# Ternary weights by rounding in the mantissa on ScalarE and a clip on VectorE, and new orders of work on all engines

## The diff under test

The ternary weight is made in another way. VectorE takes the reciprocal of the mean, ScalarE multiplies by it and adds 1.5 * 2^23 in place, so that the float32 sum is rounded to a whole number. VectorE clips to one below and one above that constant, and ScalarE subtracts it. This goes in two halves of 128x1024. The four comparisons on GpSimd and the four on VectorE are gone, and with them the shared buffer and a wait of VectorE for the finished weights ahead of batch 1's softmax. Besides this, the order of instructions is changed on GpSimd, ScalarE, TensorE and VectorE; the order of the loads and stores that SyncE issues is not.

```diff
--- before.py
+++ after.py
...
+ROUND = 1.5 * 2.0 ** 23
...
@@ -94,7 +95,7 @@
         theta_b, phi_b, g_b = cols[:, 0:1], cols[:, 1:2], cols[:, 2:3]
         out_b, scale_c, beta_c = cols[:, 3:5], cols[:, 5:9], cols[:, 9:13]
         thr = sb("thr", [P, 3])
-        above, below, abs_sum = thr[:, 0:1], thr[:, 1:2], thr[:, 2:3]
+        inverse, mean_q, abs_sum = thr[:, 0:1], thr[:, 1:2], thr[:, 2:3]
 
 
         def batch(b):
...
@@ -355,13 +356,6 @@
                 pool.wait_ge(bias_done, 1)
                 pool.tensor_tensor(B[b].fin[:, s, :], B[b].x[:, s, :], bias, ALU.add).then_inc(done[b].fin, 1)
 
-            def is_below(k):
-
-                pool.wait_ge(thr_done, 2)
-                if k:
-                    pool.wait_ge(q_done, k)
-                pool.tensor_scalar(below_w[:, :], raw_q[:, k, :], below, None, ALU.is_lt).then_inc(compared, 1)
-
             def beta_rows(k):
 
                 pool.wait_ge(cols_here, 16)
...
@@ -376,62 +370,58 @@
 
             constants()
             eps_records(0)
+            rstd_first(0)
             eps_records(1)
-            rstd_first(0)
             rstd_first(1)
             rstd(1, LN1)
             forget_blocks(0, 2)
+            forget_blocks(0, 3)
+            forget_blocks(0, 4)
             w_low(R, 0)
-            forget_blocks(0, 3)
-            w_low(R, 1)
-            forget_blocks(0, 4)
             forget_blocks(0, 5)
             forget_blocks(0, 6)
+            theta_weights_low()
+            forget_blocks(0, 7)
             beta_rows(0)
-            forget_blocks(0, 7)
+            w_low(R, 1)
+            forget_pairs(1, 0)
             w_low(O, 0)
-            theta_weights_low()
-            w_low(O, 1)
-            forget_pairs(1, 0)
             forget_pairs(1, 1)
             forget_blocks(1, 2)
+            beta_rows(1)
+            beta_rows(2)
+            forget_blocks(1, 3)
             ctx_low(0)
-            forget_blocks(1, 3)
-            beta_rows(1)
+            beta_rows(3)
             forget_blocks(1, 4)
             forget_blocks(1, 5)
             forget_blocks(1, 6)
-            beta_rows(2)
-            beta_rows(3)
             forget_blocks(1, 7)
             sum_tiles(0)
+            w_low(O, 1)
             rh_low(0, 0)
             ctx_low(1)
             rh_low(0, 1)
             m_rstd(0)
-            beta_low()
             sum_tiles(1)
-            ctx_plus(0, 0)
             rstd(0, LN2)
             m_rstd(1)
-            is_below(0)
             theta_low(0)
+            ctx_plus(0, 0)
+            beta_low()
             rstd(1, LN2)
             ctx_plus(1, 0)
             theta_low(1)
-            is_below(1)
             ctx_plus(1, 1)
             ctx_plus(0, 1)
-            is_below(2)
-            is_below(3)
             t_rstd(0)
             t_rstd(1)
             fin_sum(0, 0)
             rstd(0, LN3)
             fin_sum(0, 1)
             fin_sum(1, 0)
+            fin_sum(1, 1)
             rstd(1, LN3)
-            fin_sum(1, 1)
 
         @block.scalar
         def _(act):
...
@@ -451,6 +441,18 @@
 
                 act.wait_ge(q_here, 16)
                 act.activation(flat(wq[:, :, :]), flat(raw_q[:, :, :]), ACT.Abs, accum_out=abs_sum).then_inc(abs_done, 1)
+
+            def rounding(half):
+
+                act.wait_ge(thr_done, 2)
+                part = flat(raw_q[:, 2 * half:2 * half + 2, :])
+                act.activation(part, part, ACT.Copy, bias=ROUND, scale=inverse).then_inc(rounded, 1)
+
+            def ternary(half):
+
+                act.wait_ge(clipped, half + 1)
+                cut = slice(2 * half, 2 * half + 2)
+                act.activation(flat(wq[:, cut, :]), flat(raw_q[:, cut, :]), ACT.Copy, bias=-ROUND).then_inc(q_done, 2)
 
             def xt_high(b, part):
                 act.wait_ge(done[b].xt_mm, part + 1)
...
-            forget(1, 1)
-            candidate(1, 1)
             square_h(0, 0)
             read_gate(0, 0)
             square_h(0, 1)
+            sum_abs()
             read_gate(0, 1)
             rh_high(0, 0)
-            sum_abs()
             rh_high(0, 1)
             read_gate(1, 0)
             read_gate(1, 1)
-            beta_high()
-            theta_out(0)
             square_h(1, 0)
             square_h(1, 1)
+            beta_high()
             rh_high(1, 0)
             rh_high(1, 1)
+            theta_out(0)
+            rounding(0)
+            rounding(1)
             phi_out(0)
-            theta_out(1)
+            ternary(0)
             g_out(0)
             exp(0, 0)
+            theta_out(1)
+            ternary(1)
             exp(0, 1)
             exp(0, 2)
             phi_out(1)
+            scale_prob(0, 0)
             exp(0, 3)
-            scale_prob(0, 0)
+            g_out(1)
             scale_prob(0, 2)
-            g_out(1)
+            exp(1, 0)
             pt_copy(0, 0)
-            exp(1, 0)
             exp(1, 1)
             pt_copy(0, 1)
             pt_copy(0, 2)
             exp(1, 2)
             pt_copy(0, 3)
+            scale_prob(1, 0)
             exp(1, 3)
-            scale_prob(1, 0)
             scale_prob(1, 2)
             pt_copy(1, 0)
             pt_copy(1, 1)
             pt_copy(1, 2)
             pt_copy(1, 3)
+            square_z(0, 0)
             z_high(0, 0)
-            square_z(0, 0)
             square_z(0, 1)
             z_high(0, 1)
+            square_z(1, 0)
             z_high(1, 0)
-            square_z(1, 0)
             square_z(1, 1)
             z_high(1, 1)
...
@@ -919,40 +925,40 @@
             r_gate(1, 0)
             r_gate(1, 1)
             r_gate(1, 2)
+            theta(0)
             r_gate(1, 3)
             sum_squares(0)
-            theta(0)
             mix_upper(0, 1)
+            mean_abs()
             mix_upper(0, 0)
-            mean_abs()
             mix_lower(0, 0)
             mix_lower(0, 1)
             mix_upper(1, 0)
+            mix_upper(1, 1)
             sum_squares(1)
-            mix_upper(1, 1)
             mix_lower(1, 0)
             mix_lower(1, 1)
-            theta(1)
             phi(0)
             values(0)
             score_upper(0, 0)
+            score_lower(0, 0)
+            theta(1)
+            score_upper(0, 2)
             score_upper(0, 1)
-            score_lower(0, 0)
             score_lower(0, 1)
-            score_upper(0, 2)
             score_upper(0, 3)
             score_lower(0, 2)
+            score_lower(0, 3)
             phi(1)
-            score_lower(0, 3)
             values(1)
             score_upper(1, 0)
+            score_lower(1, 0)
             score_upper(1, 1)
-            score_lower(1, 0)
-            turn_prob(0, 0)
             score_lower(1, 1)
             score_upper(1, 2)
+            turn_prob(0, 0)
+            score_lower(1, 2)
             turn_prob(0, 1)
-            score_lower(1, 2)
             turn_prob(0, 2)
             turn_prob(0, 3)
             score_upper(1, 3)
@@ -979,11 +985,11 @@
             beta_product()
             feed_upper(0, 0)
             attn_out(1, 0)
+            turn_z(0, 1)
             attn_out(1, 1)
-            turn_z(0, 1)
+            feed_upper(0, 1)
+            turn_z(1, 0)
             feed_lower(0, 0)
-            turn_z(1, 0)
-            feed_upper(0, 1)
             feed_upper(1, 0)
             feed_lower(0, 1)
             turn_z(1, 1)
...
@@ -1036,16 +1042,16 @@
 
             def threshold():
 
-                half = 0.5 / (D * D // P)
                 dve.wait_ge(abs_mm, 1)
-                dve.tensor_scalar(above, quant_sum, half, 0.5 * Q_EPS, ALU.mult, ALU.add).then_inc(thr_done, 1)
-                dve.tensor_scalar(below, quant_sum, -half, -0.5 * Q_EPS, ALU.mult, ALU.add).then_inc(thr_done, 1)
-
-            def ternary(k):
-
-                dve.wait_ge(compared, k + 1)
-                dve.scalar_tensor_tensor(out=wq[:, k, :], in0=raw_q[:, k, :], scalar=above, in1=below_w[:, :], op0=ALU.is_gt,
-                                         op1=ALU.subtract).then_inc(q_done, 1)
+                dve.tensor_scalar(mean_q, quant_sum, 1.0 / (D * D // P), Q_EPS, ALU.mult, ALU.add).then_inc(thr_done, 1)
+                dve.wait_ge(thr_done, 1)
+                dve.reciprocal(inverse, mean_q).then_inc(thr_done, 1)
+
+            def clip(half):
+
+                dve.wait_ge(rounded, half + 1)
+                part = flat(raw_q[:, 2 * half:2 * half + 2, :])
+                dve.tensor_scalar(part, part, ROUND - 1.0, ROUND + 1.0, ALU.max, ALU.min).then_inc(clipped, 1)
 
             def bias_sum():
                 dve.wait_ge(bias_mm, 1)
@@ -1181,9 +1187,7 @@
 
 
                     dve.wait_ge(lt_here, 16)
-                    if b == 1:
-                        dve.wait_ge(q_done, KT)
-                    else:
+                    if b == 0:
                         dve.wait_ge(beta_done, KT + 1)
                 dve.wait_ge(done[b].exp, k + 1)
```

(104 more changed lines are left out.)

## The computation

```python
# recurrence
r = silu(x @ Wr); f = sigmoid(x @ Wf); c = silu(x @ Wc)
_, h = associative_scan(combine, (f, c), axis=1)
y = r * rmsnorm(h, ln_scale) @ Wo
# cross attention (input1 = layernorm(x), input2 = ctx)
scores = einsum('btl,bls->bts', theta_x, phi_x)
p = softmax(scores, axis=-1)
t_x = einsum('bts,bsl->blt', p, g_x)      # then normalized over (l, t), relu, out_w
# feed forward
def ternary_quantize(w):
    scale = jnp.mean(jnp.abs(w))
    return jnp.clip(jnp.round(w / (scale + Q_EPS)), -1.0, 1.0)
return einsum('bsi,oi->bso', layernorm(x), ternary_quantize(weight)) + bias
```

## Baseline

| | us |
|---|---|
| median of 2 runs | 113.58 (112.82 to 114.34) |
| the profiled execution | 113.67 |
| its span (slowest core) | 111.9 (110.2 to 111.9 over the cores) |
| PE busy | 105.3 (94%) |
| DVE busy | 80.1 (72%) |
| POOL busy | 58.2 (52%) |
| ACT busy | 53.8 (48%) |
| chain that ended last | PE 86%, DMA 7%, DVE 3% |
| mean granted TensorE clock over the cores | 0.916 to 0.938 of full speed |

### Profiler output for the unedited kernel

One profiled execution on the slowest core, in us unless ns is written; L12 is line 12 of the kernel. 1 busy time (PEld: TensorE's weight loads), 2 busy tenths in 40 slices (PEclk: granted clock), 3 DMA queues, 4 the chain that ended last, 5 costly groups with the idle time before them and its releaser, 6 DMA issues.

```text
span 111.9 us, 1846 instructions; the slowest of 8 cores (110.2 to 111.9 us)
## 1 busy us (share of the span) xinstructions
PE 105.3 (94%) x610; PEld 89.4 (80%) x610; DVE 80.1 (72%) x225; ACT 53.8 (48%) x97; POOL 58.2 (52%) x70
## 2 busy tenths in 40 slices
PE   2999999999999999999999999999999998999960
PEld 2998899999999999998888868688837644867740
DVE  0036789637999899989759796579683269999860
ACT  5002765828097832945730007978993400707400
POOL 5012000269749999999446968993600010169700
PEclk9999888889998888889999999998888899999997
DMA  2799999989898200000000000000000000000152
GB/s 63 74 163 240 264 282 381 219 256 346 198 253 354 111 0 0 6 0 0 0 3 3 6 0 0 0 3 0 0 0 0 0 0 0 0 6 0 62 219 94
DMA packets 3465, 10.08 MB, mean 90 GB/s; under 512 B 512, under 2 KB 512, under 8 KB 3200
## 3 DMA queue, kind: packets, MB, share of 16 engines
q1 hardware_dynamic: 3456, 9.97, 31.6%
HBM read 8.92 MB, written 1.05 MB: 89 GB/s over the span
## 4 chain that ended last, share of the span: by engine, by line
PE 86%; DMA 7%; DVE 3%; issue 0%; ACT 0%; SPq 0%
PE tree L826 8%; DMA x<-x_dram 7%; PE bank L684 5%; PE bank L686 5%; PE bank L688 5%; PE bank L744 3%; PE bank L752 3%; PE bank L746 3%; PE tree L788 3%; PE tree L777 3%; PE bank L817 3%; PE bank L699 2%; PE tree L643 2%; PE tree L699 2%; PE bank L703 2%; PE bank L707 2%
## 5 line engine op out<-in xcount | busy, mean ns | idle before, releaser
L1001 DVE BATCH_NORM_STATS2 small<-x 128x6 f32<-128x512 f32 x8 | 5.5, 684 | 8.1 <-DMA x<-x_dram 7.9
L643 PE MATMUL tree<-avg 128*128 128x128 f32 x48 | 8.9, 368 | 2.3 <-POOL centre L269 2.0
L287 POOL TENSOR_TENSOR small<-small,minus_half 128x2 f32<-128x2 f32 x5 | 4.3, 852 | 13.0 <-DVE small L1007 11.9
L643 PEld LDWEIGHTS tree<-avg 128*128 128x128 f32 x48 | 8.5, 276 | 2.5 <-POOL centre L269 2.0
L684 PE MATMUL bank<-x_hi,wr_hi 128*128 128x256 f32 x32 | 9.7, 302 | 0.0
L686 PE MATMUL bank<-x_hi,wr_lo 128*128 128x256 f32 x32 | 9.6, 301 | 0.0
L688 PE MATMUL bank<-x_lo,wr_hi 128*128 128x256 f32 x32 | 9.6, 299 | 0.0
L826 PE MATMUL tree<-pt,gx 128*128 128x512 f32 x16 | 8.8, 692 | 0.0
L324 POOL TENSOR_TENSOR small<-small,minus_half 128x1 f32<-128x1 f32 x2 | 1.1, 566 | 13.2 <-DVE small L1228 13.2
L363 POOL TENSOR_SCALAR gt<-raw_b,thr 128x512 f32<-128x512 f32 x4 | 6.3, 1566 | 3.0 <-DVE wq L1047 3.0
L686 PEld LDWEIGHTS bank<-x_hi,wr_lo 128*128 128x128 f32 x32 | 6.9, 217 | 0.0
(11 more groups left out here) (210 smaller groups left out, 352.6 us busy)
## 6 DMA issues: line engine op xcount, KB each, us to landing
x<-x_dram SPq DMA_DIRECT2D x4, 256.0 KB, 8.8
raw_a<-wf_dram SPq DMA_DIRECT2D x4, 256.0 KB, 8.9
raw_b<-wc_dram SPq DMA_DIRECT2D x2, 512.0 KB, 11.0
prob<-wr_dram SPq DMA_DIRECT2D x2, 512.0 KB, 10.7
ctx<-ctx_dram SPq DMA_DIRECT2D x2, 512.0 KB, 14.2
raw_a<-wo_dram SPq DMA_DIRECT2D x2, 512.0 KB, 12.2
raw_b<-wq_dram SPq DMA_DIRECT2D x1, 1024.0 KB, 16.4
lt<-lt_dram SPq DMA_DIRECT2D x1, 1024.0 KB, 18.9
```

Source lines behind the costliest of these rows:

```text
L643: pe.matmul(theta_bank(1)[:, 0:P], avg[:, :], avg[:, :], start=True, stop=True)
L1001: dve.bn_stats(B[b].raw[:, s, 0:6], B[b].x[:, s, :]).then_inc(done[b].raw, 1)
```

## Timing with the edit

Change in run time: +1.6%.

The changed kernel took 116.02 us (median of 12 executions, 114.54 to 116.67) against 113.69 us of the kernel before (10 executions, 112.82 to 114.81). Some executions of either kernel run longer, mostly at a lower granted TensorE clock on one die; without them the ratio is 1.0161, with a 95% interval of 1.0091 to 1.0231: slower by 1.0 to 2.6 us. The profiled execution took 115.11 us, and the span of its slowest core is 113.3 us.

A forecast was written before the change was run, and what follows sets the result against it. It took TensorE to bound the kernel where the change acts, busy 9.00 of 9.00 us from 66 to 75 us. New waits, freed time and a held store summed to near zero with a slight gain: 113.2 us, range 111.5 to 115.0.

The forecast's parts named there:

- the four new ScalarE passes: On ScalarE: four added passes over 128x1024, estimated at 1.0 us each, 4 us in all.
- the two rounding passes: On ScalarE before the first phi output at 67.70 us: free, within 10.59 us with nothing to do.
- the two ternary ones: Passes among the exponentials, where ScalarE is nearly full: about 2 us of work, 0 to 0.5 us of new waits.
- 0.34 us between the last probability scaling on ScalarE and the first transposes of the probabilities: In the softmax: slack from the scaling's end at 76.72 us to the transposes' begin at 77.06 us.
- the two VectorE clips: On VectorE: they replace four operations of about 0.71 us each and take 2.8 us at most.
- the freed GpSimd and VectorE time: Beside a full TensorE: removed comparisons and VectorE operations bring a gain of 0 to 0.5 us, mainly around the normalizations.
- this holds one store back: At the program's end: the store of one half is held until shortly before the last output operation, perhaps 0.2 us.
- The prediction's sum: Whole kernel: new waits, freed time and the held store sum to near zero with a slight gain, 113.2 us.
- strongest way to a slower kernel: Ternary passes delay exponentials and transposes by 2 us, bunched stores cost 0.5 us: 116.1 us; slower by over 2% 0.11.

## Review

### Why the prediction was wrong

The prediction was no change worth speaking of, 113.2 us with a range up to 115.0; the kernel got slower by 1.6% (116.02 against 113.69 us). The main cause is the order of the instructions at the end of the program, not the new ternary weights.

**What held.** It said that the four new ScalarE passes of about 1.0 us each would fit beside a full TensorE, the two rounding passes in an idle stretch and the two ternary ones among the exponentials with 0 to 0.5 us of new waits. They took 1.05 to 1.10 us each, and TensorE got no new wait in the softmax. It had reckoned with 0.34 us between the last probability scaling on ScalarE and the first transposes of the probabilities; that rose to 0.60 us, but a scaling on VectorE, which the same transposes read, now ends only 0.19 us ahead of them, so the room became less and still sufficed. The product of the ternary weight with the bias row began at a median of 93.90 us in place of 94.33. It had bounded the two VectorE clips by 2.8 us; they took 1.34 us. With the new ternary weights alone in the kernel before, the end was unchanged; the time, 113.22 against 112.58 us with overlapping ranges, leaves open whether they cost anything.

**The step that failed.** It said that the freed GpSimd and VectorE time would bring 0 to 0.5 us, mainly around the normalizations. It never looked at what the new GpSimd list does there, and has no term for it. The main cause of the slowdown is the order of the instructions behind the bias product, in two places:

- On GpSimd the last sum with the bias row moved ahead of a power (to the -0.5, for the layer normalization), so that three sums run on end (3.82 us) and the third begins just ahead of VectorE's last normalization. VectorE then waits until that GpSimd instruction has ended: the normalization took 1.80 us in place of 0.77 in six cores, and in the other two the 128x2 operation ahead of it took 1.3 us in place of 0.17. TensorE waited for it, and the stretch from the bias product to the last output operation grew from 13.54 to 14.39 us. The Trainium skill, page "SBUF — State Buffer", section "Who interferes with whom", states the rule: a VectorE instruction with two SBUF inputs contends with a GpSimd instruction that reads SBUF, and whichever issues first keeps the other out for the whole instruction. By that rule the trace agrees for the sums: 1.80 us beside the third sum, 0.75 us once the power goes first, and 0.69 us all along for an operation with one input in PSUM. It is not borne out for every overlap, as far as GpSimd's rough spans tell: an earlier normalization that began 0.06 to 0.07 us behind a power of 0.71 us took its 0.75 us in all eight cores. And the 128x2 operation that waited reads one tensor from SBUF, so it was not two inputs that caught it.
- On VectorE the second output operation of batch 0 moved behind the first one of batch 1. The prediction saw that this holds one store back, and put it at 0.2 us. Two are late: SyncE's list, which is unchanged, issues batch 0's second store ahead of batch 1's first, so that three stores of 256 KB are issued within 1.0 us (108.77 to 109.76 us), where before they were spread over 3.3 us. The rest behind the last output operation grew from a median of 3.35 to 4.00 us, and by more in three of the experiments (to 4.23 to 4.39 us). The step is a term that was mis-sized: 0.65 us by the profiles, and 1.35 us by the times of two kernels that differ in this order alone (GpSimd's put back in both: 114.05 against 112.70 us; the rest was 4.39 against 3.06 us). With the output operation put back in its place that rest was 3.12 us again.

By the medians both together are 0.85 + 0.65 = 1.50 us, less the 0.43 us by which the bias product began earlier: 1.07 us; the mean of the spans rose by as much, from 111.24 to 112.31 us. The times say 1.0 to 2.6 us.

The prediction's sum did not follow from its own terms either: waits of 0 to 0.5 us, a gain of 0 to 0.5 us and 0.2 us for the store, from 113.58 us, give 113.3 to 114.3 us, and 113.2 us lies below all of it.

**What shows it.** With the power put back ahead of the last sum and the output operation put back in its place, and all else of the change kept, the kernel took 112.70 us against 112.58 us of the kernel before on the same chip. With these orders alone put into the kernel before, old ternary weights and all, and VectorE's 128x2 operation moved ahead of the normalization as the change has it, its time grew by the factor 1.0196 (1.0170 to 1.0222); 0.64 us of a wait for ScalarE stood in that, which the changed kernel doesn't have. Either one undone alone gave a part, where the changed kernel stood at 1.016: 1.013 with the power put back, where the stretch before the last output operation shrank from 14.39 to 13.69 us, and 1.008 with the output operation put back, where the rest behind it shrank from 4.00 to 3.12 us. That VectorE waits for one GpSimd instruction to end is shown by the changed kernel with the last sum cut into two halves: the normalization took 1.24 us in place of 1.80 in four cores, and in the other four it and the 128x2 operation ahead of it were each held by one half.

**The side it named.** The prediction's strongest way to a slower kernel was the ternary passes delaying the exponentials by 2 us, and the stores adding 0.5 us, 116.1 us in all. The time, 116.02 us, came near that by luck: the softmax gave no delay. Only the bunched stores came true, at 0.65 us by the profiles and 1.35 us by the times; the other part, VectorE's wait for GpSimd, it did not name.

### What to carry to other kernels

Where all orders change, read the new lists at the end of the program first, where no later work hides a wait: for each VectorE operation on the way to the last product, a tiny one too, ask which GpSimd instruction will be running when it starts. A GpSimd instruction that nobody waits for soon belongs behind the one that VectorE's next critical operation can't meet, and a store that can leave early should leave early. Compare the order in which results get ready with the order in which the stores are issued: here one late result held two stores. An operation that took far longer than its sisters of the same shape (1.80 us beside 0.75) had waited inside its duration here, and the list of waits showed only what that did to TensorE.

### What the runs showed of the hardware that had not been expected

- A GpSimd sum holds up tiny VectorE operations too: 1.31 us for a 128x2 operation that takes 0.17 us and reads one tensor from SBUF. A 128x1 operation beside such a sum kept its 0.15 us; what tells the two apart is open. It works both ways: GpSimd's 128x2 power took 1.14 us in place of 0.71 where the normalization came first. But where a power came first, neither it (0.71 us) nor the normalization (0.75 us) took longer.
- Cutting the GpSimd instruction in two halved the single wait (0.49 and 0.60 us in place of 1.05 and 1.14), but in half of the cores two VectorE operations in a row were each caught by one half, and there the stretch was no shorter (14.52 us).
- The kernel before took 109.09 us on one chip and 112.58 us on another. The mean granted TensorE clock of its cores was 0.98 to 1.00 on the first and 0.92 to 0.97 on the second, and 0.92 to 0.94 in the profile before, at 113.67 us.
